# Mixed attention values stored with two neighbouring heads innermost

## The diff under test

`an` is laid out as (token tile, head pair, column, head of the pair) in place of (token tile, head, column). VectorE then writes the two heads of a pair side by side, a run of 8 bytes, before it steps to the next pair, and a moving operand of the value matmul is read with a step of 8 bytes in place of 4. The number of instructions, their element counts and the order of the work are as they were.

```diff
-        an = sb("an", [P, TT, H, AW])
+        an = sb("an", [P, TT, HP, AW, 2])
...
-        raw = [an[:, 0, 0:8, 0:T], an[:, 0, 8:16, 0:T], an[:, 1, 0:8, 0:T]]
+        an_flat = an[:].rearrange("p t a c b -> p t (a c b)")
+        raw = [an_flat[:, t_, a:a + 8 * T].rearrange("p (a m) -> p a m", m=T) for t_, a in ((0, 0), (0, 8 * T), (1, 0))]
...
-                                      v[:, jt, h * DH:(h + 1) * DH], an[:, jt, h, cols],
+                                      v[:, jt, h * DH:(h + 1) * DH], an[:, jt, h // 2, cols, h % 2],
...
-                    V.tensor_tensor(an[:, :, :, CQ], bank[2][:, 0:TT * H].rearrange("p (t g) -> p t g", t=TT),
-                                    qrs[:].unsqueeze(2).to_broadcast([P, TT, H]), ALU.mult).then_inc(dve_r.sem, 1)
+                    V.tensor_tensor(an[:, :, :, CQ, :], bank[2][:, 0:TT * H].rearrange("p (t a b) -> p t a b", t=TT, b=2),
+                                    qrs[:].unsqueeze(2).unsqueeze(3).to_broadcast([P, TT, HP, 2]), ALU.mult)\
+                        .then_inc(dve_r.sem, 1)
...
-                            V.memset(an[:, :, :, ONE], 1.0).then_inc(setup_dve.sem, 1)
+                            V.memset(an[:, :, :, ONE, :], 1.0).then_inc(setup_dve.sem, 1)
...
-                    V.tensor_tensor(an[:, jt, :, c:c + 64].rearrange("p g c -> p c g"),
-                                    mix_place(n)[:, :].rearrange("p (c g) -> p c g", g=H),
-                                    rstd[:, n % 2, :].unsqueeze(2).to_broadcast([P, 64, H]), ALU.mult)\
+                    V.tensor_tensor(an[:, jt, :, c:c + 64, :].rearrange("p a c b -> p c a b"),
+                                    mix_place(n)[:, :].rearrange("p (c a b) -> p c a b", a=HP, b=2),
+                                    rstd[:, n % 2, :].unsqueeze(2).unsqueeze(3).to_broadcast([P, 64, HP, 2]), ALU.mult)\
                         .then_inc(dve_r.sem, 1)
```

## The program it belongs to

```python
attn = jax.nn.softmax(dots, axis=-1)
attn = jnp.einsum('bhij,hg->bgij', attn, reattn_w)
mean = jnp.mean(attn, axis=1, keepdims=True)
var = jnp.var(attn, axis=1, keepdims=True)
attn = (attn - mean) * jax.lax.rsqrt(var + LN_EPS)
attn = attn * ln_gamma[None, :, None, None] + ln_beta[None, :, None, None]
out = jnp.einsum('bhij,bhjd->bhid', attn, v)
```

## Where the time went without the edit

| | |
|---|---|
| median of 3 runs | 904.35 us (901.05 to 905.14) |
| profiled execution, its time | 896.37 us |
| profiled execution, its span | 894.6 us |
| TensorE matmul busy | 735.4 us, 82% |
| VectorE busy | 683.3 us, 76% |
| ScalarE busy | 438.7 us, 49% |
| GpSimd busy | 180.2 us, 20% |
| mixing of one batch, 314 to 342 us | VectorE 26.20 us busy, TensorE 23.09, ScalarE 17.79, GpSimd 10.47 |
| share of the chain of waits: VectorE writing `an`, line 1263 | 4% |
| share of the chain of waits: value matmul, line 670 | 2% |

### One profiled run, no edit

The page is one execution under the profiler, slowest core; times in us unless marked ns, Lnnn a source line. Parts: engine busy times, 40 slices in busy tenths (PEclk is TensorE's granted clock), DMA queues, the critical chain, the costliest instruction groups (busy, mean ns, idle before and its releaser), DMA issues.

```text
span 894.6 us, 14228 instructions
## 1 busy us (share of the span) xinstructions
PE 735.4 (82%) x4514; PEld 525.0 (59%) x4514; DVE 683.3 (76%) x1442; ACT 438.7 (49%) x1198; POOL 180.2 (20%) x367
## 2 busy tenths in 40 slices
PE   2758689988897989898898889898989889788654
PEld 2435466756574757566675667575766567456421
DVE  2587778788968896888878886889788896869444
ACT  1004536564647355744656355735475464646310
POOL 1207123013300242013301231023201330013000
PEclk9869799999998999999998999899999999989877
DMA  8400400140005000321014000410023000500000
GB/s 305 143 0 22 167 25 1 52 138 7 30 3 161 33 29 0 100 87 35 0 38 150 6 29 0 143 51 29 0 84 104 13 1 19 171 7 7 1 7 5
DMA packets 28102, 49.26 MB, mean 55 GB/s; under 512 B 2715, under 2 KB 9124, under 8 KB 27812
## 3 DMA queue, kind: packets, MB, share of 16 engines
q1 hardware_dynamic: 24340, 45.34, 15.2%
q10 hardware_dynamic: 3728, 3.49, 1.2%
HBM read 13.16 MB, written 2.11 MB: 17 GB/s over the span
## 4 chain that ended last, share of the span: by engine, by line
PE 33%; DVE 23%; issue 23%; ACT 8%; POOL 6%; DMA 6%; SPq 1%; POOLq 0%; ACTq 0%; DVEq 0%
PE big L534 5%; PE small L685 5%; PE big L551 5%; DMA pg<-pst 5%; PE small L534 5%; DVE an L1263 4%; PE big L617 4%; DVE pst L1185 3%; ACT pst L917 2%; DVE var L1220 2%; DVE mx L1192 2%; PE small L670 2%; ACT ot L1006 1%; PE big L715 1%; DMA tok_b<-in_tok_b 1%
## 5 line engine op out<-in xcount | busy, mean ns | idle before, releaser
L617 PEld LDWEIGHTS big<-w_mix,pg 128*128 128x128 f32 x1024 | 124.0, 197 | 48.2 <-DVE an L1263 37.4
L617 PE MATMUL big<-w_mix,pg 128*128 128x128 f32 x1024 | 130.9, 285 | 25.2 <-DVE an L1263 23.4
L917 ACT ACTIVATE pst<-big,nb 128x256 f32<-128x256 f32 x256 | 117.9, 474 | 47.2 <-DVE nb L1195 24.0
L1263 DVE TENSOR_TENSOR an<-big,rstd 128x1024 f32<-128x1024 f32 x64 | 131.6, 2057 | 2.8 <-DVE rstd L1250 0.2
L1192 DVE TENSOR_REDUCE mx<-big 128x4 f32<-128x1024 f32 x64 | 78.3, 1223 | 26.4 <-PE big L551 25.8
L938 ACT ACTIVATE sqb<-big 128x1024 f32<-128x1024 f32 x64 | 65.0, 1018 | 58.9 <-PE big L617 58.9
L551 PE MATMUL big<-qk_t 64*128 64x256 f32 x512 | 73.9, 408 | 20.3 <-ACT qk_t L900 20.3
L1220 DVE TENSOR_REDUCE var<-sqb 128x64 f32<-128x1024 f32 x64 | 76.5, 1203 | 0.8 <-ACT sqb L938 0.8
L1185 DVE TENSOR_SCALAR pst<-pst,rr 128x256 f32<-128x256 f32 x256 | 72.8, 349 | 0.0
L551 PEld LDWEIGHTS big<-qk_t 64*128 64x128 f32 x512 | 44.8, 188 | 45.6 <-ACT qk_t L900 27.1
L640 PE MATMUL small<-w_qkv,xnv 128*128 128x512 f32 x128 | 61.7, 605 | 4.0 <-DVE h L1363 4.0
(11 more groups left out here) (200 smaller groups left out, 1224.7 us busy)
## 6 DMA issues: line engine op xcount, KB each, us to landing
pg<-pst SPq DMA_DIRECT2D x128, 256.0 KB
w_qkv<-in_w_qkv SPq DMA_DIRECT2D x1, 3072.0 KB
xt<-in_x_t SPq DMA_DIRECT2D x8, 256.0 KB, 2.9
xr<-in_x_tok SPq DMA_DIRECT2D x8, 256.0 KB, 2.6
out<-h SPq DMA_DIRECT2D x16, 128.0 KB
an<-in_gate_t ACTq DMA_DIRECT2D x1, 1024.0 KB, 9.3
an<-in_up_t ACTq DMA_DIRECT2D x1, 1024.0 KB, 25.1
an<-in_down_t ACTq DMA_DIRECT2D x1, 1024.0 KB, 27.5
```

The source lines that it names most:

```text
L617: last = mm(mix_place(n)[:, i * P:(i + 1) * P], pg[:, hf * (IB // 2) + i, it * T + jt * P:it * T + (jt + 1) * P], w_mix[:], start=True, st ...
L917: last = A(pst[:, g % 2, h % GH, it, :], big[p % 2][:, (j * TT + it) * T:(j * TT + it + 1) * T], ACT.Exp, bias=nb[:, h, it:it + 1], scale= ...
L1263: V.tensor_tensor(an[:, jt, :, c:c + 64].rearrange("p g c -> p c g"), mix_place(n)[:, :].rearrange("p (c g) -> p c g", g=H), rstd[:, n % 2 ...
```

## A guess before measuring

VectorE was taken to hold each batch's mixing stage, about 28 of some 98 us, with TensorE's waits bounding the gain. About 3 us a batch, 24 us in all, gave 880 us, range 862 to 902.

## Measured

Run time went down by 2.8%.

The changed kernel takes 876.09 us (median of 4 runs, 874.84 to 879.50), against 902.7 us for the kernel before, timed beside it. The ratio is 0.9717, with a 95% interval of 0.9665 to 0.9768, so 26.6 us are saved. The profiled execution spans 873.1 us against 894.6.

A forecast was written before the change was run, and what follows sets the result against it.

The forecast's parts named there:

- The scaling of 1,024 elements: VectorE operation writing the mixed values in each batch's mixing stage, 64 times 2057 ns; predicted 1.2 to 1.4 us each.
- 42 to 53 us of VectorE: Predicted total VectorE time saved on the 64 operations that write the mixed values, not all of it on the path.
- The reason I gave: In mixing, TensorE's overlapping waits (23.4 us matmuls, 37.4 us weight loads) bound the gain; then TensorE, ScalarE, GpSimd set pace.
- My 24 us: Predicted whole-kernel gain from shorter TensorE waits in the mixing stages, about 3 us a batch.
- the feared loss: Value matmul reading every second float could slow down; a small slowdown would hide in waiting; slower kernel given chance 0.12.
- the worst case: Value matmul at half rate: 74 us more TensorE, 42 us added after hiding, 24 us gained, 922 us; slower 0.12.
- the wait for ScalarE behind a group: About half a microsecond after each 1.16 us group of 16 value matmuls, predicted to hide a small slowdown.

## Review

### Why the prediction was right

The forecast was 880 us (862 to 902), 24 us less than before; measured were 876.09 us, 26.6 us less than the kernel before beside it.

- **The main cause is that VectorE's writes stopped falling in a different 16-byte stretch each time.** The scaling of 1,024 elements fell from 2057 to 1225 ns, which I had put at 1.2 to 1.4 us. In the old layout, turning the walk alone, so that one head's columns were written side by side, gave 1224 ns and 870.5 us. In the new layout, taking the two writes of a pair apart gave 1991 ns and 905.05 us. Moving the pairs by 4 bytes, so that half of them straddle a 16-byte boundary, gave 1589 ns and 884.94 us.
- **The saving on the scaling is twice the gain in time.** I expected 42 to 53 us of VectorE and counted 24 us of it; the scaling saved 53.2 us and the kernel 26.6. The reason I gave holds: what counts is TensorE's wait for a free PSUM buffer, and past that other work sets the pace. Against the 21.5 us between the two profiled spans, the matmuls waited 15.5 us less for the scaling (23.4 to 7.9 us), and the mixing matmuls were busy 4.6 us less (130.9 to 126.3 us), for which no run shows the cause. The limit shows when the operation is made shorter still: with half of the scaling left out, 34.1 us less, the kernel took 872.4 us, not measurably less than the changed one. In the mixing of one batch TensorE's matmuls stood still for 5.70 us before the change, 3.00 us after it and 2.63 us with half of the scaling, while they were busy for 20.7 us in both of the latter.
- **The size of the gain was counted with no sum behind it.** My 24 us are about the whole of the 23.4 us that the matmuls waited, as if all of that wait would go and nothing else would change. A third of it stayed, and other time went. So the direction and the mechanism were foreseen, but that 24 came so near to 26.6 is partly luck.
- **The strided matmul read was the feared loss, and it is small.** I had priced the worst case, half the rate, at 922 us. A step of 8 bytes took a group of 16 matmuls from 1.16 to 1.20 us; 64 groups of 0.04 us make 2.6 us, an estimate of what it adds to TensorE's work, and part of it is taken out of the wait for ScalarE behind a group. The fear was not idle: with four heads innermost and a step of 16 bytes a group took 1.92 us, and the kernel 913.17 us, although the scaling stayed at 1225 ns.
- **One cost was not in the sum.** The new shape of the buffer also made three setup loads of 1 MB gapless, with 1040 packets on their queue in place of 3728, and with them the first loads that TensorE needs land later: its first wait is 19.5 us in place of 16.6. With the old rows put back it was 16.1 us, and the load that it waits for landed after 9.5 us and not 12.5. The time of that kernel, 874.25 us, is not separable from 876.09, so how much of the 3 us reaches the end stays open.

### What to carry to other kernels

When a VectorE operation takes much longer than another with as many elements (1.7 times here), look at where its neighbouring writes fall: here two floats within one aligned 16 bytes were enough to bring it to the time of a contiguous write, and four gave no more. Before a layout is changed for it, see whether the walk can be turned so that the scatter falls on a PSUM read, which cost nothing here, and leave the other readers of the buffer alone. Price a shorter operation by the wait it ends, not by its own time: here half of it came through, and past that almost nothing.

### What the runs showed of the hardware beyond what was expected

- A VectorE read of PSUM with a step of 64 bytes ran as fast as a contiguous one: 1224 ns for 1,024 floats, against 1225.
- Two neighbouring fp32 writes of VectorE to SBUF lose the full rate when a 16-byte boundary lies between them, although they are only 4 bytes apart: 1589 ns with half of the pairs so placed, against 1225 with none.
- The moving read of an fp32 matmul hardly minds a step of 8 bytes (274 to 277 ns) but does mind 16 bytes (410 ns). Moving the operand by 4 bytes at a step of 8 changed nothing (278 ns).
- Three gapless setup loads, with 1040 packets on their queue in place of 3728, landed twice as fast (13.3 against 27.5 us for the last), and every one of the five traces with them shows the first wait of TensorE 2 to 4 us longer than the three without.
